# Attention kernel with block transposes through DRAM: the moved blocks come back in two halves, and slots of the schedule are shifted

## The chip, the cores and the metric

The kernel runs on one core of one Trainium2 chip. The metric is the time of one execution on the device in microseconds (us), given as the median of several runs. Engines are called by their names in the profile: PE (TensorE; PEld is its weight load), ACT (ScalarE), DVE (VectorE), POOL (GpSimd), and SP (SyncE), which here issues every transfer.

## The reference

Sixteen images with 512 channels and 32x32 pixels go through a group norm, an attention over the 1024 pixels with 8 heads of 64 channels, a projection and a residual.

```python
N, Cc, H, W = x.shape
S = H * W
h = _group_norm(x, norm_w, norm_b)
qkv = jnp.einsum('nchw,oc->nohw', h, qkv_w) + qkv_b[None, :, None, None]
q, k, v = jnp.split(qkv, 3, axis=1)
q = q.reshape(N, NUM_HEADS, HEAD_DIM, S)
...
attn = jnp.einsum('nhds,nhdt->nhst', q, k) * scale
attn = jax.nn.softmax(attn, axis=-1)
out = jnp.einsum('nhst,nhdt->nhds', attn, v)
out = out.reshape(N, Cc, H, W)
out = jnp.einsum('nchw,oc->nohw', out, proj_w) + proj_b[None, :, None, None]
return out + x
```

## The kernel before

**Work and steps.** An image is four pairs of heads (p = 0 to 3), a pair is 16 score tiles of 128 queries by 1024 keys. The program runs through 64 steps per image, q = 16 p + i, with one tile to a step: 1024 steps in all. Each engine has its own program, written out in a fixed order over q; semaphores tie them. Numbers are kept as two parts, hi and lo (the rest), so every product needs two or three passes.

**A tile's way.** PE makes the scores of tile i+2 in step i (`scores`, line 651, into one of two `ps_s` buffers). DVE takes their maximum in step i (`max_tile`, line 910). ACT makes the exponentials of tile i+1 in step i (`exp_tile`, line 774) into one of two buffers `prob`. The probabilities then must be transposed:

- Tiles with i%4 of 0 or 1 are transposed by PE (`transpose_p`, line 635) in steps i%4 of 0 and 1; ACT copies the hi part (line 782), DVE subtracts for the lo part (`pt_lo_tile`, line 916).
- Tiles with i%4 of 2 or 3 ("moved tiles") are transposed in blocks of 32x32 by DVE (`turn_tile`, line 922), written to DRAM (`write_turned`, line 414, 512 KB), and both tiles of a quad of steps are read back together in another order (`read_turned`, line 424: four transfers of 256 KB, one for each 32 partitions), in step 0 of the next quad, once PE has used the blocks before them. Two steps later ACT copies the hi part (`moved_hi`, line 791, two halves of 1024 columns), POOL makes the lo part (`moved_lo`, line 1172), and two steps after that PE uses them.

Every even step has a group of 16 products with V (`pv_group`, line 674): odd groups, in steps with i%4 = 0, use the moved blocks; even groups, in steps with i%4 = 2, use what PE transposed. Their sums are copied and added one step later (`o_copy`, `o_add`, line 939). The exponentials of the next tile in the same `prob` buffer wait until a moved tile is written out (semaphore `p_out`).

**Fill.** In the odd steps PE also works ahead: chunks of 12 matmuls (line 581, bank `ps_f`) for Q, K, V of the next pair (`QKV_SLOTS`, six chunks a pair) or for the projection of the image before (`PROJ_SLOTS`, eight an image). All 32 odd steps of an image hold one. A chunk needs `ps_f` free: its QKV result is taken out by ACT one step later (`qkv32`, line 803), its projection result by DVE one step later (`proj_out`, line 1016). POOL splits Q and K into hi and lo (`split_kq`, lines 1157 and 1163), and SP moves them between partitions four steps after the chunk (`copy_k`, `move_q`, lines 392 to 400). The scores of the next pair's first tile, in step 14 of a pair, need its K and the first half of its Q. The next image is normalized in `NORM_SLOTS` (DVE) and `H_SLOTS` (ACT hi, POOL lo: line 1144) and is needed by the first chunk of the next image (`h_ready`).

**SP.** SP goes through the same 64 steps; it waits on each transfer's semaphore in that order, and all behind it waits too. In step 2 of a pair it also spreads the reciprocals of the sums (`spread_r`: it writes `rT` to DRAM, line 405, waits until that has landed, and reads it twice, lines 407 and 408).

## Time and profile before

| | us |
|---|---|
| runs | 4517.58, 4525.21, 4529.32 (median 4525.21) |
| the profiled execution: its time, its span | 4544.82, 4543.0 |
| busy in the span: PE, PEld, DVE, ACT, POOL | 4087.2, 3462.9, 3098.9, 2860.5, 2885.6 |
| share of the 16 DMA engines, main queue | 74.1% of the span |
| mean granted TensorE clock | 0.971 |

The span of 4543 us over 1024 steps gives 4.44 us a step. PE is busy for 90% of the span; its idle time stands in short waits, each of which has a line in the list of waits.

### The profile page before, as it was taken

The page shows a single profiled execution, that of the slowest core. Times are in us where ns is not written, and L with a number is a line of the kernel's source. Part 1 is how long each engine was busy: PE and PEld are TensorE (multiplying, and loading weights), DVE is VectorE, ACT ScalarE, POOL GpSimd, SP SyncE. Part 2 cuts the span into 40 slices and gives each one's busy share as a digit, 9 for nine tenths or more (in the row PEclk, how much of TensorE's full clock was granted, in tenths as well). Part 3 has the DMA queues.
Part 4 walks back from the last instruction along what each step waited for, and adds up shares of the span by engine and source line. Part 5 has one row for each costly group of instructions (what it writes and reads, how often), then busy time and mean ns, then how long its engine had stood idle before and what let it go on. Part 6 is the DMA issues. An engine that isn't in the chain of part 4 may idle for free.

```text
span 4543.0 us, 74229 instructions
## 1 busy us (share of the span) xinstructions
PE 4087.2 (90%) x23168; PEld 3462.9 (76%) x23168; DVE 3098.9 (68%) x4032; ACT 2860.5 (63%) x4881; POOL 2885.6 (64%) x1738
## 2 busy tenths in 40 slices
PE   6889989999898998999989989998999989999896
PEld 5677778777777777777778777777777777777785
DVE  6666767667676666767667676676766767676674
ACT  4566666666666665666666666666666666666563
POOL 3567666666666666666666656666666666566653
PEclk9999999999999999999999999999999999999998
DMA  7767777777777777777777777777777777777675
GB/s 228 196 171 208 219 208 204 202 219 215 203 213 199 209 214 209 217 205 202 215 203 217 210 203 210 211 215 203 204 206 214 216 203 213 198 211 214 182 217 158
DMA packets 585942, 938.53 MB, mean 207 GB/s; under 512 B 46544, under 2 KB 318160, under 8 KB 585552
## 3 DMA queue, kind: packets, MB, share of 16 engines
q1 hardware_dynamic: 585552, 933.56, 74.1%
q8 instruction: 217, 3.56, 0.4%
q14 instruction: 173, 1.42, 0.1%
HBM read 521.81 MB, written 310.90 MB: 183 GB/s over the span
## 4 chain that ended last, share of the span: by engine, by line
PE 42%; DMA 27%; issue 7%; ACT 7%; SPq 6%; POOL 6%; DVE 5%; ACTq 1%; DVEq 0%; POOLq 0%
PE ps_f L581 15%; DMA pt_lo<-p_scr 14%; PE ps_o L674 12%; PE ps_s L651 9%; DMA p_scr<-prob 5%; PE ps_t L635 5%; SPq L424 4%; DMA Q<-kq 4%; ACT pt_hi L791 3%; POOL pt_lo L1172 3%; DMA r_scr<-rT 2%; DVE prob L922 2%; ACT kq L803 1%; DMA out<-res 1%; ACT prob L774 1%
## 5 line engine op out<-in xcount | busy, mean ns | idle before, releaser
L1172 POOL TENSOR_TENSOR pt_lo<-pt_lo,pt_hi 128x1024 fp32r<-128x1024 f32 x512 | 1221.5, 2386 | 851.0 <-ACT pt_hi L791 807.2
L910 DVE TENSOR_REDUCE nmax<-ps_s 128x1 f32<-128x1024 f32 x1024 | 1245.7, 1217 | 704.0 <-PE ps_s L651 660.9
L774 ACT ACTIVATE prob<-ps_s,nmax 128x1024 f32<-128x1024 f32 x1024 | 1147.2, 1120 | 660.0 <-DMA p_scr<-prob 548.1
L651 PE MATMUL ps_s<-K,Q 128*128 128x512 f32 x4096 | 1187.1, 412 | 165.1 <-DMA Q<-kq 111.9
L581 PE MATMUL ps_f<-h_hi,w_ring 128*128 128x512 f32 x3024 | 1056.8, 411 | 202.8 <-ACT kq L803 124.2
L674 PE MATMUL ps_o<-pt_hi,V 128*128 128x256 f32 x4096 | 1061.3, 295 | 39.5 <-DMA p_scr<-prob 19.0
L674 PE MATMUL ps_o<-pt_lo,V 128*128 128x256 f32 x4096 | 1034.9, 288 | 0.0
L651 PEld LDWEIGHTS ps_s<-K,Q 128*128 128x128 f32 x4096 | 737.6, 192 | 343.9 <-DMA Q<-kq 106.1
L791 ACT CAST pt_hi<-pt_lo 128x1024 fp32r<-128x1024 f32 x512 | 511.2, 1046 | 658.2 <-DMA pt_lo<-p_scr 626.6
L581 PEld LDWEIGHTS ps_f<-h_hi,w_ring 128*128 128x128 f32 x3024 | 582.0, 192 | 391.6 <-ACT kq L803 168.1
L674 PEld LDWEIGHTS ps_o<-pt_hi,V 128*128 128x128 f32 x4096 | 803.0, 196 | 61.4 <-DMA p_scr<-prob 22.9
L674 PEld LDWEIGHTS ps_o<-pt_lo,V 128*128 128x128 f32 x4096 | 803.7, 196 | 11.1
L916 DVE TENSOR_TENSOR pt_lo<-ps_t,pt_hi 128x512 fp32r<-128x512 f32 x1024 | 658.0, 683 | 190.5 <-ACT pt_hi L782 189.2
L782 ACT CAST pt_hi<-ps_t 128x512 fp32r<-128x512 f32 x1024 | 553.1, 593 | 249.8 <-PE ps_t L635 246.2
L922 DVE STREAM_TRANSPOSE prob<-prob 128x1024 f32<-128x1024 f32 x512 | 628.0, 1227 | 2.5
L581 PE MATMUL ps_f<-h_lo,w_ring 128*128 128x512 f32 x1512 | 601.7, 398 | 0.0
L635 PEld LDWEIGHTS ps_t<-ident,prob 128*128 128x128 f32 x4096 | 482.9, 143 | 111.4 <-DVE pt_lo L916 46.7
L635 PE MATMUL ps_t<-ident,prob 128*128 128x128 f32 x4096 | 557.0, 278 | 5.0 <-DVE pt_lo L916 4.7
L939 DVE TENSOR_TENSOR U<-ps_o,o_tmp 64x256 f32<-64x256 f32 x512 | 215.6, 421 | 475.7 <-ACT o_tmp L815 232.4
L1180 POOL TENSOR_TENSOR U<-U,R 128x1024 f32<-128x1024 f32 x64 | 153.5, 2398 | 351.3 <-DVE U L939 344.1
L1163 POOL TENSOR_TENSOR K<-kq,K 64x512 fp32r<-64x512 f32 x252 | 329.6, 1308 | 17.3
L1163 POOL TENSOR_TENSOR kq<-kq,Q 64x512 f32<-64x512 f32 x256 | 327.7, 1280 | 17.5
(99 smaller groups left out, 3612.0 us busy)
## 6 DMA issues: line engine op xcount, KB each, us to landing
p_scr<-prob SPq DMA_DIRECT2D x512, 512.0 KB, 3.7
pt_lo<-p_scr SPq DMA_DIRECT2D x1024, 256.0 KB, 4.8
w_ring<-w_scr SPq DMA_DIRECT2D x251, 512.0 KB, 3.7
K<-K SPq DMA_DIRECT2D x256, 256.0 KB, 5.9
x_t<-x SPq DMA_DIRECT2D x64, 512.0 KB, 4.9
Q<-kq SPq DMA_DIRECT2D x256, 128.0 KB, 4.4
R<-r_scr SPq DMA_DIRECT2D x128, 256.0 KB, 3.9
res<-x SPq DMA_DIRECT2D x120, 256.0 KB, 3.6
```

The costliest lines, as they stand in the source:

```text
L581: last = nc.tensor.matmul(bank, w(wh, k), mov[:, k, cols], start=(j == 0), stop=(j == len(steps) - 1))
L635: last = nc.tensor.transpose(ps_t[:, cols], prob[:, i % 2, cols], ident[:])
L651: last = nc.tensor.matmul(ps_s[:, i % 2, half * HALF:(half + 1) * HALF], Q[:, par, hd, t * P128:(t + 1) * P128], keys, start=(hl == 0), st ...
L674: last = nc.tensor.matmul(ps_o[:, 0:GW], V[:, par, t, g // 4, :], probs, start=(t == 0 and j == 0), stop=(t == ST - 1 and j == 1))
L774: nc.scalar.activation(prob[:, i % 2, :], ps_s[:, i % 2, :], ACT.Exp, bias=nmax[:, i % 2:i % 2 + 1], accum_out=rsum[:, par, i:i + 1]).then ...
L782: nc.scalar.copy(pt_half(pt_hi, i, half), ps_t_half(half)).then_inc(pt_hi_done, 1)
L791: nc.scalar.copy(moved_half(pt_hi, half), moved_half(pt_lo, half).bitcast(fp32)).then_inc(moved_hi_done, 1)
L910: nc.vector.tensor_reduce(nmax[:, i % 2:i % 2 + 1], ps_s[:, i % 2, :], AX, ALU.max, negate=True).then_inc(max_done, 1)
L916: nc.vector.tensor_tensor(pt_half(pt_lo, i, half), ps_t_half(half), as32(pt_half(pt_hi, i, half)), ALU.subtract).then_inc(pt_lo_done, 1)
L922: nc.vector.transpose(prob[:, i % 2, :], prob[:, i % 2, :]).then_inc(turned, 1)
L1163: ins = nc.gpsimd.tensor_tensor(lo, kq32[rows[hd], half, :], hi[hd].bitcast(fp32), ALU.subtract)
L1172: nc.gpsimd.tensor_tensor(moved_half(pt_lo, half), moved_half(pt_lo, half).bitcast(fp32), moved_half(pt_hi, half).bitcast(fp32), ALU.subtr ...
```

## The change

There are six edits. They compute the same thing.

1. The moved blocks come back in two halves. The scratch `p_scr` gets eight planes of 128 columns in place of four of 256, so a write goes out in pieces of 512 bytes (before 1024), and a read comes in pieces of 1024 bytes (before 2048) and is eight transfers of 128 KB. SP issues the first four when PE is halfway through the odd group (new semaphore `half_pv_done`) and the others when the group is done. The keys of moved tiles are ordered by halves to match.
2. ACT copies half 0 at the end of step i%4 = 2, behind `qkv32`, and half 1 in the next step, behind the exponentials.
3. DVE transposes the blocks of tile i+1 in step i, behind the maximum of tile i+2.
4. PE's wait for `p_out` of the second moved tile is before the fourth of the eight key blocks of an odd group (before: before the last).
5. The chunks for the next image's first pair move from steps 49 to 59 to steps 45 to 55, the projection chunks from 45, 47 to 57, 59; the residual is loaded in the chunk's own step, not one before. `VT_SLOTS` follow.
6. `H_SLOTS` close up (40 to 43), and two of the four lo parts there go from POOL to DVE (`h_lo_tile`).

```diff
-QKV_SLOTS = [b + 2 * c for b in (1, 13, 29, 49) for c in range(CHUNKS)]
-VT_SLOTS = [b + 7 + 2 * j for b in (1, 13, 29, 49) for j in range(PIECES)]
-PROJ_SLOTS = [25, 27, 41, 43, 45, 47, 61, 63]
+QKV_SLOTS = [b + 2 * c for b in (1, 13, 29, 45) for c in range(CHUNKS)]
+VT_SLOTS = [b + 7 + 2 * j for b in (1, 13, 29, 45) for j in range(PIECES)]
+PROJ_SLOTS = [25, 27, 41, 43, 57, 59, 61, 63]
...
-H_SLOTS = [40, 42, 44, 46]
+H_SLOTS = [40, 41, 42, 43]
...
-    p_scr = nc.dram_tensor("p_scr", [GRP // 2, QUADS, P128, 2, S // QUADS], fp32, kind="Internal").ap()
+    p_scr = nc.dram_tensor("p_scr", [GRP // 2, 2 * QUADS, P128, 2, P128], fp32, kind="Internal").ap()
...
         def moved_half(pt, half):
-            return moved(pt, slice(half * ST // 2, (half + 1) * ST // 2)).rearrange("p q t s -> p q (t s)")
+            return pt[:, 1].rearrange("p t s -> p (t s)")[:, half * S:(half + 1) * S]
...
-            def read_turned(k, pv):
-                if pv is None:
-                    sp.wait_ge(p_out[1], 16)
-                else:
-                    sp.wait_ge(pv_done, pv)
-                for j in range(QUADS):
-                    sp.dma_start(pt_lo[j * SQ:(j + 1) * SQ, 1].rearrange("p t s -> p (t s)")
-                                 .rearrange("p (a f) -> p a f", a=QUADS).bitcast(fp32),
-                                 p_scr[k, j].rearrange("(a p) x f -> p a (x f)", p=SQ)).then_inc(pt_in[j], 16)
+            def read_turned(k, products):
+                for half in range(2):
+                    if products is None:
+                        sp.wait_ge(p_out[1], 16)
+                    else:
+                        sp.wait_ge(half_pv_done if half == 0 else pv_done, products[half])
+                    for j in range(QUADS):
+                        dst = moved_half(pt_lo, half)[j * SQ:(j + 1) * SQ].rearrange("p (a f) -> p a f", a=QUADS)
+                        sp.dma_start(dst.bitcast(fp32), p_scr[k, half * QUADS + j].rearrange("(a p) x f -> p a (x f)", p=SQ)
+                                     ).then_inc(pt_in[half][j], 16)
...
-                    if (c := proj_at(q + 1, has_prev, has_next)) is not None:
+                    if (c := proj_at(q, has_prev, has_next)) is not None:
                         load_res(n - 1, c)
...
-                    if g % 2 == 1 and t == ST - 1 and not (...):
+                    if g % 2 == 1 and t == ST // 2 - 1 and not (...):
                         pe.wait_ge(p_out[1], 16 * moved_group(P, 2 * g) + 32)
...
+                    if g % 2 == 1 and t == ST // 2 - 1:
+                        last.then_inc(half_pv_done, 1)
                 last.then_inc(pv_done, 1)
...
-                    elif i % 2 == 0 and i > 2:
-                        moved_hi(P, i // 4 - 1, None if at_first(P) and i == 6 else product_count(P, i - 2))
+                    elif i % 2 == 1 and i > 3:
+                        moved_hi(P, i // 4 - 1, 1, None if at_first(P) and i == 7 else product_count(P, i - 3))
...
                         qkv32(n * PAIRS + j[0], j[0] % PAIRS, j[1])
+                    if i % 4 == 2 and i > 2:
+                        moved_hi(P, i // 4 - 1, 0, None if at_first(P) and i == 6 else product_count(P, i - 2))
...
-                    if by_moves(i):
-                        turn_tile(P, i)
                     if i + 2 < TILES:
                         max_tile(P, i + 2)
                     elif p < PAIRS - 1 or has_next:
                         max_tile(P + 1, i + 2 - TILES)
+                    if by_moves(i + 1):
+                        turn_tile(P, i + 1)
...
+                        if (k := found(H_SLOTS, q - 1)) is not None and k < 2:
+                            h_lo_tile(n + 1, k)
```

What the edits do to the order of an engine is seen best in its list of instructions. These are ACT's rows before, in the first image, from step 18 (i = 2 of the second pair) to the first row of step 20. `L774` is the exponentials, `L791` with x2 the copies of both moved halves, `L803` the result of a chunk, `L815` the copy of a product.

```order
L774 ACTIVATE prob,rsum<-ps_s,nmax 128x1024
L791 CAST pt_hi<-pt_lo 128x8x128 x2
L803 ACTIVATE v<-ps_f,b_qkv 128x512
L774 ACTIVATE prob,rsum<-ps_s,nmax 128x1024
L815 COPY o_tmp<-ps_o 64x256
L774 ACTIVATE prob,rsum<-ps_s,nmax 128x1024
```

The same stretch of ACT after the change (line numbers are those of the changed file: 780, 796, 808, 820):

```order
L780 ACTIVATE prob,rsum<-ps_s,nmax 128x1024
L808 ACTIVATE v<-ps_f,b_qkv 128x512
L796 CAST pt_hi<-pt_lo 128x1024
L780 ACTIVATE prob,rsum<-ps_s,nmax 128x1024
L796 CAST pt_hi<-pt_lo 128x1024
L820 COPY o_tmp<-ps_o 64x256
L780 ACTIVATE prob,rsum<-ps_s,nmax 128x1024
```

The chunk's result now goes ahead of both copies, and the second copy has gone behind the next exponentials. The other place is DVE. These are its rows before, from step 21 (i = 5 of the same pair) to step 23: `L910` is the maximum, `L916` the lo part of a tile that PE transposed, `L939` the sum of a product, `L927` a lo part of V, `L922` the block transpose.

```order
L910 TENSOR_REDUCE nmax<-ps_s 128x1
L916 TENSOR_TENSOR pt_lo<-ps_t,pt_hi 128x4x128 x2
L939 TENSOR_TENSOR U<-ps_o,o_tmp 64x4x2x32
L927 TENSOR_TENSOR V<-ps_o,V 128x4x64
L922 STREAM_TRANSPOSE prob<-prob 128x1024
L910 TENSOR_REDUCE nmax<-ps_s 128x1
L922 STREAM_TRANSPOSE prob<-prob 128x1024
L910 TENSOR_REDUCE nmax<-ps_s 128x1
```

And after the change (lines 920, 932, 926, 949, 937):

```order
L920 TENSOR_REDUCE nmax<-ps_s 128x1
L932 STREAM_TRANSPOSE prob<-prob 128x1024
L926 TENSOR_TENSOR pt_lo<-ps_t,pt_hi 128x4x128 x2
L949 TENSOR_TENSOR U<-ps_o,o_tmp 64x4x2x32
L937 TENSOR_TENSOR V<-ps_o,V 128x4x64
L920 TENSOR_REDUCE nmax<-ps_s 128x1
L932 STREAM_TRANSPOSE prob<-prob 128x1024
L920 TENSOR_REDUCE nmax<-ps_s 128x1
```

The first block transpose of a quad has passed the lo part, the sum and the part of V. The second stands where it stood, between the two maxima; it only goes ahead of what follows the maximum in its step, such as `proj_out`.

## Rows read from the trace of the kernel before

The step numbers named with the groups are those of one image, the eighth, which begins at 1999.65 us.

**Rows 1.** The page: busy times by engine, and the main transfer queue.

```profile
PE 4087.2 (90%) x23168; PEld 3462.9 (76%) x23168; DVE 3098.9 (68%) x4032; ACT 2860.5 (63%) x4881; POOL 2885.6 (64%) x1738
...
q1 hardware_dynamic: 585552, 933.56, 74.1%
```

**Rows 2.** The chain of waits, whole span: total us, times, longest us.

```profile
ACT pt_hi L791 <- DMA pt_lo<-p_scr: 626.6, 245, 6.4
ACT prob L774 <- DMA p_scr<-prob: 548.1, 291, 5.9
...
PE ps_f L581 <- ACT kq L803: 124.2, 100, 5.0
PE ps_s L651 <- DMA Q<-kq: 111.9, 32, 7.8
PE ps_f L581 <- ACT v L803: 78.5, 60, 2.8
PE ps_s L651 <- ACT prob L774: 50.3, 72, 3.8
...
PE ps_o L674 <- POOL pt_lo L1172: 11.3, 10, 4.3
```

**Rows 3.** Stretches: steps 2-4, steps 50-52, steps 26-28; length, then busy us.

```profile
2008.98:2022.28 13.30, 10.73 (x66) 9.11 (x64) 6.29 (x6) 6.37 (x10) 8.58 (x6) 1.00 0.61 183
...
2214.45:2226.44 11.99, 10.51 (x65) 9.10 (x64) 6.28 (x6) 5.42 (x9) 7.64 (x5) 1.00 0.73 219
2116.44:2127.00 10.56, 10.56 (x69) 9.53 (x68) 8.62 (x11) 7.04 (x12) 6.81 (x4) 1.00 0.92 272
```

**Rows 4.** Timeline, steps 58 and 59: ACT, then PE (start, length, idle before).

```profile
2250.16 2.00 ACT L791 CAST pt_hi<-pt_lo 128x1024 fp32r<-128x1024 f32 x2 [2.19 <-DMA pt_lo<-p_scr]
...
2252.80 0.50 PE L581 MATMUL ps_f<-h_hi,w_ring 128*128 128x512 f32 x1 [0.68 <-ACT kq L803]
```

**Rows 5.** Timeline, steps 2 to 4: three issues of SP, then ACT.

```profile
2010.06 0.38 SPq L414 DMA_DIRECT2D p_scr<-prob  x1
...
2015.36 0.48 SPq L407 DMA_DIRECT2D R<-r_scr  x1
...
2016.60 0.52 SPq L414 DMA_DIRECT2D p_scr<-prob  x1
...
2021.02 1.11 ACT L774 ACTIVATE prob<-ps_s,nmax 128x1024 f32<-128x1024 f32 x1 [3.27 <-DMA p_scr<-prob]
```

**Rows 6.** Timeline, steps 57 and 58: DVE, then PE's even product group.

```profile
2247.24 0.41 DVE L927 TENSOR_TENSOR V<-ps_o,V 128x256 fp32r<-128x256 f32 x1
2247.57 1.23 DVE L922 STREAM_TRANSPOSE prob<-prob 128x1024 f32<-128x1024 f32 x1
...
2248.90 0.28 PE L674 MATMUL ps_o<-pt_hi,V 128*128 128x256 f32 x1
```

**Rows 7.** Timeline, POOL, steps 2 to 8: first and last of 10 groups.

```profile
2013.17 2.36 POOL L1172 TENSOR_TENSOR pt_lo<-pt_lo,pt_hi 128x1024 fp32r<-128x1024 f32 x1 [7.30 <-ACT pt_hi L791]
...
2035.97 2.37 POOL L1172 TENSOR_TENSOR pt_lo<-pt_lo,pt_hi 128x1024 fp32r<-128x1024 f32 x1 [0.16 <-POOL pt_lo L1172]
```

**Rows 8.** Timeline, steps 61 and 62: SP's issues, then PE's scores.

```profile
2259.61 1.75 SPq L424 DMA_DIRECT2D pt_lo<-p_scr  x4
2261.47 0.49 SPq L399 DMA_DIRECT2D Q<-kq  x1
...
2267.03 1.19 PE L651 MATMUL ps_s<-K,Q 128*128 128x512 f32 x4 [2.65 <-DMA Q<-kq]
```

**Rows 9.** Issues: KB each, median us from issue to landing.

```profile
p_scr<-prob SPq DMA_DIRECT2D x512, 512.0 KB, 3.7
...
w_ring<-w_scr SPq DMA_DIRECT2D x251, 512.0 KB, 3.7
```

**Rows 10.** Timeline, steps 42 and 43: DVE's projection result, then PE's next chunk.

```profile
2185.67 0.72 DVE L1016 SCALAR_TENSOR_TENSOR res<-ps_f,b_p,res 128x512 f32<-128x512 f32 x1
...
2187.07 0.39 PE L581 MATMUL ps_f<-a_hi,w_ring 128*128 128x512 f32 x1
```

70 lines of the change are left out of this document (38 added, 32 removed).

## Prediction

> **What bounds the kernel now.** I read the page first: PE is busy for 90% of the span, the others for 63 to 68%, and the main transfer queue holds the DMA engines for 74.1% [rows 1]. So PE's program sets the time, and what can be won is its idle time. The second view is therefore the chain of waits. PE waits for ACT to take a chunk out of `ps_f` for 124.2 + 78.5 = 202.7 us, for Q to arrive 111.9 us in 32 waits, and for exponentials 50.3 us [rows 2]. The third view, stretches of three steps cut at the starts of PE's scores, says what a quad costs without waits: steps 26 to 28 take 10.56 us with PE busy throughout, while the same three steps at the start of a pair take 13.30 us in the first pair and 11.99 us in the last [rows 3]. The fourth view, the timeline, gives the mechanism of the biggest wait: ACT stands 2.19 us until the moved blocks have landed, copies them for 2.00 us, and only then takes the chunk, for which PE then stands 0.68 us more [rows 4]. ACT's stand for these blocks sums to 626.6 us over 245 of 256 quads, and its wait for the written tiles to 548.1 us [rows 2].
>
> **The change part by part.** The sum is made against the profiled execution, 4544.82 us around a span of 4543.0. That is 20 us above the median of the runs; I carry the difference over, not the total.
>
> *Q of the next image's first pair.* Of the two Q waits an image has, one is at step 62. SP issues Q behind a block read (2259.61, 1.75 us) at 2261.47, in step 61, and PE resumes at 2267.03, idle 2.65 us [rows 8]. The chunk moves from step 57 to 53, so SP moves Q in step 57, and it has four steps of 4 us for what takes 6 us now. This wait goes whole: half of 111.9, **-55 us**. The other, in the first pair, stays: its slots don't move.
>
> *Chunks ahead of the copies.* Twelve chunks an image are taken out in a step i%4 = 2, three to a pair. Behind the change the result comes 0.1 to 0.3 us after the matmuls, so this wait (202.7 us) goes as such; the question is which wait is next. In the first quad of each pair it is SP: it writes tile 2 (2010.06), spreads the reciprocals, for which it stands until 2015.36, and writes tile 3 only at 2016.60; the exponentials for which that buffer is needed start 4.42 us later, at 2021.02 [rows 5]. PE's step 5 began at 2022.28 in that pair: the chain already ended there with the chunk's wait inside it. The change brings the first block transpose forward by the lo part and the sum, but `r_copy`, the chain's second input, comes one transpose (1.23 us, [rows 6]) later. Between nothing and the 2.1 us that these quads cost too much (below) I take the middle, 1.0 us. And in the first pair of an image POOL works without a gap from 2013.17 to 2038.34, ten groups, and its last group is what PE's odd products need in step 8 [rows 7]; that wait is already in the list, 11.3 us in ten places [rows 2]; the second half of the blocks reaches POOL no sooner than now, since it is behind the exponentials. That pair wins nothing until step 8. So 48 pairs by 1.0 = **-48 us**. The other eight chunks an image have no such chain. By rows 3 the first quads cost about 12.65 - 10.56 = 2.1 us too much, 64 x 2.1 = 134 us, which leaves 202.7 - 134 = 69 us for the others. They win that but for 2 us: **-67 us**.
>
> *The halves.* The first half is asked for half a product group sooner (an estimate: 1 us of a step of 4.4), and is half as long; the copy of half 0 stands at the end of its step, when it has landed. I cost the copies at nothing: they are the same 2 x 1.0 us, hidden by PE's 4.4 us steps. What is late next is POOL, which gets half 1 behind the exponentials; it takes 2.4 us for half 0 [rows 7], which covers the second copy and the exponentials ahead of it.
>
> *Exponentials.* The tile after a moved tile waits for its landing. The first of a quad is transposed behind one maximum now, not behind the lo part and the sum. PE's own wait for it is only 50.3 us [rows 2], and I take **-15 us** of that, since faster steps ask for it sooner.
>
> *What DVE's new order costs.* At an even product group PE needs the sum of the last one, and the part of V where there is one. That ends at 2247.65 and the group starts at 2248.90: 1.25 us of room, into which a transpose of 1.23 us now goes [rows 6]. Hand-over included it is late by some 0.15 us, in the 12 of 16 such steps of an image that have a V part or `r_copy` behind the sum: 12 x 16 x 0.15 = **+25 us** (29, less some where PE is late anyway). Bounds: 0, if PE is late in all; 0.6 us in each of 256 quads, +154, if DVE starts half a transpose late.
>
> *The projection result behind a transpose.* In steps i%4 = 2 `proj_out` ends at 2186.39, the next chunk starts at 2187.07: 0.68 us of room, again for 1.23 us [rows 10]. That is 0.55 us late in four places of 15 images, **+33 us**. Bounds: 0, and 1.2 us each, +72, if the residual, loaded a step later now, lands late too.
>
> *SP.* Eight issues take 3.5 us where four take 1.75 [rows 8]. Half of them go out before the group is done; what follows in SP's order (K, Q, residual) is 0.8 us later. Nothing waits for it except Q in step 14 and the loads at the turn of an image: **+12 us**. The lo parts given to DVE free POOL, and the next image's h is ready for step 45 by a small margin (POOL gets there about as late as PE): 0, bounds 0 and 1.5 us in 15 images.
>
> *Smaller pieces.* The writes have twice as many packets, and the reads too: 262,144 and 131,072 more, on 585,552 [rows 1]. No row has writes in such pieces. A write of 512 KB in pieces of 1 KB lands in 3.7 us, a load of 512 KB in pieces of 4 KB in 3.7 us too [rows 9]: at that size pieces cost nothing one can see, and I take 0. The upper bound is a cost of 0.5 us to each write, at ACT's 291 waits for one [rows 2]: +146. The Trainium skill ("DMA: Bandwidth & Descriptors", Why small descriptors are slow (HBM only)) speaks against the change here: it gives each packet a fixed overhead of three cycles, so that two of 512 bytes take 38 cycles where one of 1024 takes 35. By that, an estimate from the page, a write would take 9% longer, and the sum would be some 100 us higher if all 291 waits felt it.
>
> Sum: -55 - 48 - 67 - 15 + 25 + 33 + 12 = -115 us. Profiled execution 4430, median 4525 - 115 = **4410 us**.
>
> **The rivals.**
> *Everything is won (B).* If the chain in the first quads shortens by the full 2.1 us and DVE's order costs nothing, because exponentials are there early and the maximum is too: -55 - 203 - 15 + 12 = -261, 4264, and with half of the costs 4290 us. For it: the quad of 10.56 us ran with the DMA engines at 0.92 [rows 3]. Against: SP's stand between 2010.06 and 2015.36 is not touched.
> *Only Q is won (C).* PE waits instead for the exponentials, for POOL and for SP, as it does in the first pair. Then -55 + 70 of new waits in full, or with a part of them -10: 4500 to 4540 us. For it: 548.1 us of ACT's waits are for landings, POOL's ten groups without a gap. Here the change would not do what it does to the order.
> *Slower by DVE's order (D).* If DVE reaches the transpose before its exponentials are there, it stands, and the lo part, the sum and PE's products stand behind it. The room is 1.25 us [rows 6]; with 1.23 for the transpose each further us is paid in full, in 256 quads. At 0.45 us it eats the gain of 115, at 0.75 us the kernel is at 4410 + 192 = 4600 us. Against: in steps 57 and 58 exponentials come well ahead.
> *Slower by small pieces (E).* The fixed part of each packet doubles. The mean packet takes 0.741 x 16 x 4543 / 585,552 = 92 ns; a third of that for 393,216 more is 0.74 ms, 16% more of the DMA engines, at 90%; the writes then land 0.5 us later: 4410 + 146 = 4556 us. This is what the page named above would lead to.
>
> **How the numbers follow.** Chances: mine (A) 0.52, B 0.18, C 0.14, D 0.09, E 0.07. A's own range is 4350 to 4470, from the bounds of the terms. The forecast is A's, 4410. The range for 8 in 10 takes in A and most of B and C: 4300 to 4530. A measurement of this kernel can tell a difference of about 0.3% (14 us) from none: faster is A, B and 0.08 of C, 0.78; the same 0.05; slower 0.17.
>
> **What the profile after would show.** PE's wait for `ps_f` from ACT falls from 202.7 to under 60 us; the waits for Q number 17 or so, not 32. ACT's wait for `pt_lo<-p_scr` falls from 626.6 to under 150 us; that for `p_scr<-prob` stays over 300. The first quads of a pair take 11.5 to 13 us still. New lines: PE waits for DVE's `U`, `V` or `rT` at its even product groups, and for `res` at a chunk, 0.5 us each. If the landing of `p_scr<-prob` is above 4.2 us, or the main queue's share is above 85%, E is right; if PE waits for DVE over 120 us, D. I am wrong if the first quads are free of waits (B), or if POOL's `pt_lo` becomes PE's largest wait (C).

## The result: 1.3% faster, less than half of the forecast

The changed kernel takes 4474.53 us (median of 4 runs, 4467.55 to 4477.62) against 4527.26 us of the kernel before on the same chip, a ratio of 0.9874, interval 0.9853 to 0.9896. The forecast was 115 us of gain; 57 us came (1.26% of 4527; the ratio is taken from the means of the runs, the medians differ by 52.7). A second set on another chip gave 4489.08 us, 0.9886 (0.9852 to 0.9920). The profiled execution took 4477.62 us, its span 4475.8 us, its clock 0.969. The page of the profile after, as [rows 1]:

```profile
PE 4079.6 (91%) x23168; PEld 3479.1 (78%) x23168; DVE 3161.5 (71%) x4062; ACT 2865.5 (64%) x4881; POOL 2828.9 (63%) x1708
...
q1 hardware_dynamic: 995152, 933.63, 75.3%
```

The waits after, to be laid beside [rows 2] (total us, times, longest us):

```profile
ACT prob L780 <- DMA p_scr<-prob: 872.5, 376, 5.3
...
PE ps_o L678 <- DMA p_scr<-prob: 119.1, 63, 2.8
...
PE ps_s L655 <- DMA Q<-kq: 61.1, 17, 5.0
...
PE ps_s L655 <- ACT prob L780: 51.5, 29, 3.8
DVE res L1026 <- DMA res<-x: 45.4, 31, 3.2
PE ps_f L584 <- DVE res L1026: 42.6, 30, 2.7
...
PE ps_o L678 <- POOL pt_lo L1185: 29.0, 30, 1.6
...
ACT pt_hi L796 <- DMA pt_lo<-p_scr: 25.2, 26, 2.8
```

PE's wait for ACT at `ps_f`, 203 us, is gone, and so is ACT's stand for the blocks (626.6 to 25.2). In their place PE waits 119.1 us for the second written tile, for which it waited 19.0 us in 18 places before, and 42.6 us for projection results. Its wait for exponentials stayed (50.3, now 51.5). The landings, against [rows 9]:

```profile
p_scr<-prob SPq DMA_DIRECT2D x512, 512.0 KB, 4.1
pt_lo<-p_scr SPq DMA_DIRECT2D x2048, 128.0 KB, 3.2
w_ring<-w_scr SPq DMA_DIRECT2D x251, 512.0 KB, 3.9
```

And steps 2 to 4 and 50 to 52 of the eighth image, which starts at 1969.48 us, cut as in [rows 3]:

```profile
1978.32:1993.97 15.65, 12.04 (x66) 9.98 (x64) 6.53 (x9) 7.35 (x12) 8.18 (x6) 0.93 0.75 207
2183.24:2196.44 13.20, 10.86 (x68) 9.28 (x66) 6.09 (x8) 5.54 (x9) 7.59 (x5) 1.00 0.85 226
```

Both are longer than before (13.30 and 11.99), but one image misleads here: the eighth has a granted clock of 0.93 in the first stretch after, and over twelve images steps 2 to 4 take 14.04 us after and 14.73 before, steps 50 to 52 13.19 and 12.13. So for the rest of this document I cut every trace at PE's scores into steps and averaged each step over images 2 to 13, where the first image is 0. Each column is one execution, and executions of one kernel differ by up to 0.5% (that of "copies last" is 13 us below its kernel's median). In us, with three of the experiments below:

| steps | before | after | copies last | first four | Q between |
|---|---|---|---|---|---|
| 63 to 1 | 13.34 | 17.51 | 13.45 | 15.42 | 16.82 |
| 2-5, 18-21, 34-37 | 57.71 | 56.31 | 57.30 | 55.02 | 54.77 |
| 6 to 14 | 42.17 | 41.57 | 41.62 | 42.15 | 38.53 |
| 15 to 17 | 12.18 | 12.14 | 12.18 | 12.15 | 14.30 |
| 22-33, 38-41 | 64.35 | 61.63 | 62.30 | 62.07 | 61.55 |
| 42 to 44 | 11.49 | 14.59 | 11.71 | 11.74 | 11.86 |
| 45 to 53 | 36.85 | 37.90 | 36.45 | 36.26 | 36.53 |
| 54 to 60 | 28.02 | 26.29 | 26.08 | 26.49 | 26.36 |
| 61 and 62 | 11.55 | 7.37 | 11.73 | 10.15 | 7.70 |
| 64 steps | 277.65 | 275.31 | 272.83 | 271.45 | 268.40 |

So the Q wait's 4.2 us an image were won in steps 61 and 62, and lost again at the turn of the image (+4.2) and in steps 42 to 44 (+3.1). The first and the last image, which differ, give 17.1 and 14.8 us of the gain.

The two places in the trace after. At step 43, DVE and PE:

```profile
2151.63 2.32 DVE L1039 TENSOR_TENSOR h_lo<-x_t,h_hi 128x1024 fp32r<-128x1024 f32 x1
...
2153.88 1.21 DVE L920 TENSOR_REDUCE nmax<-ps_s 128x1 f32<-128x1024 f32 x1
2155.01 1.23 DVE L932 STREAM_TRANSPOSE prob<-prob 128x1024 f32<-128x1024 f32 x1
...
2156.17 0.70 DVE L1026 SCALAR_TENSOR_TENSOR res<-ps_f,b_p,res 128x512 f32<-128x512 f32 x1
2156.93 0.50 PE L584 MATMUL ps_f<-a_hi,w_ring 128*128 128x512 f32 x1 [2.59 <-DVE res L1026]
```

Ahead of the projection result stand a lo part of h, a maximum and a transpose, and PE waits 2.59 us. The granted clock of step 43 is 0.87 on average, 1.00 before. At the turn, SP, DVE and PE:

```profile
2236.98 0.98 SPq L439 DMA_DIRECT2D res<-x  x1
...
2242.65 0.75 DVE L1026 SCALAR_TENSOR_TENSOR res<-ps_f,b_p,res 128x512 f32<-128x512 f32 x1 [3.01 <-DMA res<-x]
...
2242.68 1.20 PE L655 MATMUL ps_s<-K,Q 128*128 128x512 f32 x4 [3.18 <-ACT prob L780]
...
2245.67 1.23 DVE L920 TENSOR_REDUCE nmax<-ps_s 128x1 f32<-128x1024 f32 x1 [2.27 <-issue]
```

The last instruction of DVE's image is the projection result of step 63. Its residual is issued at 2236.98; DVE stands 3.01 us for it, and only then goes back to the loop's start (2.27 us), where the next maximum is. But PE is late before that: it has stood 3.18 us ahead of the next image's first scores, which begin as the late residual is taken in. It did not wait for ACT there, as the row has it: the tile whose exponentials these scores need was done by 2237.85. It waited for its own jump back to the loop's start, a branch that its sequencer began right behind the first matmul of step 63's chunk. The jump before and after (ns: least, median, most; the least is the last one, which isn't taken):

```profile
L279 PEldq COMPARE_BRANCH  x14: 83/3750/4090, 607.9 to 4216.3; - x14
```

```profile
L280 PEldq COMPARE_BRANCH  x14: 83/5789/5949, 583.4 to 4164.7; - x14
```

Before, the chunk's 3 us of matmuls cover the jump, and PE stands 0.18 us on average; after, 3.06. Two things make it late. The chunk starts 0.06 us behind DVE's projection result, where there were 1.47 us of room, and the jump takes 2.04 us longer. In the kernels below its median is 3.5 to 3.9 us where DVE has its old order (and with the transpose of even steps put back), and 5.0 to 5.8 us with the new order. With the new order the last tile's write of 512 KB is issued ahead of the jump, mostly by 0.8 us; with the old one mostly behind its start. Of 208 jumps in sixteen traces, the 116 with the write 0.3 us or more ahead took 4.3 to 5.9 us, the others 3.3 to 5.1, three of them above 4.5; and the DMA engines were busy for 0.97 of the jump's first 3.4 us after, 0.49 before. That the write makes the jump longer is argued from this; no run moved the write alone.

Behind that stand the granted clock is low in most images. Step 0 of the seventh and of the eighth image, length, busy us, clock, DMA:

```profile
1691.36:1696.81 5.45, 5.45 (x29) 4.94 (x30) 3.15 (x4) 2.37 (x4) 0.18 (x1) 0.69 0.33 106
1969.48:1973.36 3.88, 3.88 (x29) 3.63 (x30) 1.50 (x2) 2.02 (x3) 0.03 (x1) 1.00 0.22 76
```

PE does the same work in both, behind a stand of 3.06 and of 3.05 us, in 5.45 us with a mean clock of 0.69 and in 3.88 us with 1.00 (the full 2.4 GHz). Nine of twelve images have the low clock there after, none before. So of the turn's +4.2 us, step 63 has +3.5 (the jump 2.0, the late start 1.4), step 0 has +1.4 (the clock), and step 1 gives 0.7 back.

### The profile page after: what moved, and what is told of

The parts are those of the page before. It is cut to its first block, busy times and chain, and to the rows that moved or that the text cites. A ratio compares the mean times of both kernels' runs of the same rounds, so it can differ in the third digit from the quotient of the medians.

```text
span 4475.8 us, 76030 instructions
## 1 busy us (share of the span) xinstructions
PE 4079.6 (91%) x23168; PEld 3479.1 (78%) x23168; DVE 3161.5 (71%) x4062; ACT 2865.5 (64%) x4881; POOL 2828.9 (63%) x1708
## 3 DMA queue, kind: packets, MB, share of 16 engines
q1 hardware_dynamic: 995152, 933.63, 75.3%
## 4 chain that ended last, share of the span: by engine, by line
PE 51%; DMA 17%; SPq 9%; POOL 8%; issue 7%; DVE 6%; ACT 1%; DVEq 0%; ACTq 0%; POOLq 0%
PE ps_f L584 17%; PE ps_o L678 14%; PE ps_s L655 13%; DMA p_scr<-prob 7%; PE ps_t L639 6%; SPq L427 6%; DMA r_scr<-rT 5%; POOL pt_lo L1185 3%; POOL K L1176 2%; DMA res<-x 2%; DMA Q<-kq 2%; DVE pt_lo L926 1%; DVE prob L932 1%; PE ps_o L629 1%; DVE nmax L920 1%
## 5 line engine op out<-in xcount | busy, mean ns | idle before, releaser
L1185 POOL TENSOR_TENSOR pt_lo<-pt_lo,pt_hi 128x1024 fp32r<-128x1024 f32 x512 | 1239.7, 2421 | 772.7 <-ACT pt_hi L796 745.4
L655 PE MATMUL ps_s<-K,Q 128*128 128x512 f32 x4096 | 1186.4, 413 | 118.2 <-DMA Q<-kq 61.1
L678 PE MATMUL ps_o<-pt_hi,V 128*128 128x256 f32 x4096 | 1091.7, 301 | 189.8 <-DMA p_scr<-prob 119.1
L584 PE MATMUL ps_f<-h_hi,w_ring 128*128 128x512 f32 x3024 | 1012.8, 396 | 1.5 <-issue 1.2
L655 PEld LDWEIGHTS ps_s<-K,Q 128*128 128x128 f32 x4096 | 750.7, 195 | 272.2 <-ACT prob L780 67.4
L926 DVE TENSOR_TENSOR pt_lo<-ps_t,pt_hi 128x512 fp32r<-128x512 f32 x1024 | 648.0, 672 | 181.9 <-ACT pt_hi L788 181.1
L584 PEld LDWEIGHTS ps_f<-h_hi,w_ring 128*128 128x128 f32 x3024 | 568.4, 188 | 117.5 <-issue 2.6
L584 PE MATMUL ps_f<-h_lo,w_ring 128*128 128x512 f32 x1512 | 589.3, 390 | 0.0
L796 ACT CAST pt_hi<-pt_lo 128x1024 fp32r<-128x1024 f32 x512 | 532.9, 1041 | 25.5 <-DMA pt_lo<-p_scr 25.2
L584 PE MATMUL ps_f<-a_hi,w_ring 128*128 128x512 f32 x960 | 340.6, 417 | 42.7 <-DVE res L1026 42.6
L1176 POOL TENSOR_TENSOR kq<-kq,Q 64x512 f32<-64x512 f32 x256 | 334.5, 1307 | 17.5
```

What stands on the lines that cost most here:

```text
L584: last = nc.tensor.matmul(bank, w(wh, k), mov[:, k, cols], start=(j == 0), stop=(j == len(steps) - 1))
L655: last = nc.tensor.matmul(ps_s[:, i % 2, half * HALF:(half + 1) * HALF], Q[:, par, hd, t * P128:(t + 1) * P128], keys, start=(hl == 0), st ...
L678: last = nc.tensor.matmul(ps_o[:, 0:GW], V[:, par, t, g // 4, :], probs, start=(t == 0 and j == 0), stop=(t == ST - 1 and j == 1))
L796: nc.scalar.copy(moved_half(pt_hi, half), moved_half(pt_lo, half).bitcast(fp32)).then_inc(moved_hi_done, 1)
L926: nc.vector.tensor_tensor(pt_half(pt_lo, i, half), ps_t_half(half), as32(pt_half(pt_hi, i, half)), ALU.subtract).then_inc(pt_lo_done, 1)
L1176: ins = nc.gpsimd.tensor_tensor(lo, kq32[rows[hd], half, :], hi[hd].bitcast(fp32), ALU.subtract)
```

## Experiments

Ratios are to the kernel before on the same chip. Theory 1 was at first that DVE's order makes the losses, the rivals the slots, the halves and PE's new wait; the theory changed on the way. Kernels stand against each other over several chips; the changed kernel itself gave 0.9874 and 0.9886 on two.

| kernel | edits of the change in it | ratio | interval |
|---|---|---|---|
| copies last | ACT's order | 0.9846 | 0.9819-0.9873 |
| slots only | slots, h on DVE | 0.9958 | 0.9942-0.9975 |
| last and slots | both of these | 0.9825 | 0.9799-0.9850 |
| no halves | these, DVE's order | 1.0065 | 1.0046-1.0084 |
| old turn | all but DVE's order | 1.0191 | 1.0174-1.0208 |
| first four | edits 1 to 4 | 0.9755 | 0.9729-0.9781 |
| halves, old order | 1, 2, 4 | 0.9949 | 0.9933-0.9966 |
| order, no halves | ACT's and DVE's order | 1.0039 | 1.0023-1.0055 |

**Residual a step earlier.**

```diff
-if (c := proj_at(q, has_prev, has_next)) is not None:
+if (c := proj_at(q + 1, has_prev, has_next)) is not None:
     load_res(n - 1, c)
```

> The changed kernel with one edit undone: SP loads the residual one step before the projection chunk again. Theory (late residual): in the changed kernel PE waits 2.6 us for DVE's projection result in step 43 and loses about 3.5 us around the turn of the image, because the residual lands late; both go, PE's wait for res falls from 42.6 to under 20 us, and the time falls by 50 to 120 us, to 4355 to 4425 us. Rival (DVE's order is what costs): the projection result still stands behind the block transpose, and the time falls by less than 20 us.

Measured 0.9796 (0.9771 to 0.9820): 0.8% better than the changed kernel, some 35 us, between what theory and rival had. The turn fell only from 17.5 to 16.6 us, steps 2 to 5 from 19.3 to 16.6, and step 43 stayed (7.75, now 7.61). The late residual costs, but it is neither what holds step 43 nor most of the turn's loss: PE still stands 2.52 us ahead of the next image, and its jump takes 5.28 us.

**The spread one step later.**

```diff
-if i == 2 and (p > 0 or has_prev):
+if i == 3 and (p > 0 or has_prev):
     spread_r(P - 1, (p - 1) % 2)
```

> The changed kernel with SP's spreading of the reciprocals moved from step 2 of a pair, between the writes of the two moved tiles, to step 3, behind the second. Theory (SP stands for the reciprocals and the second tile is written late): the first three steps from step 2 of a pair fall from 13.5 us to about 11.5, PE's wait for the written tile from 119 to under 30 us, the time by 60 to 130 us, to 4345 to 4415 us. Rival (small pieces land late, or DMA is full): the writes land as late as before, and the time moves by less than 20 us.

Measured 0.9825 (0.9799 to 0.9851), 0.5% or 22 us better than the changed kernel, not 60 to 130. PE's wait for p_scr in the odd groups is gone and each first quad is 2.1 to 2.5 us shorter, so SP's stand for the spread is what holds them. But steps 6 to 9 take 21.65 us in place of 17.76, steps 22 to 33 1.7 us more, 54 to 60 1.9 us more.

**PE's wait for the second tile, taken by SP.**

```diff
-if g % 2 == 1 and t == ST // 2 - 1 and not (...):
-    pe.wait_ge(p_out[1], 16 * moved_group(P, 2 * g) + 32)
...
 sp.wait_ge(half_pv_done if half == 0 else pv_done, products[half])
+if half == 0:
+    sp.wait_ge(p_out[1], 16 * products[0] + 16)
```

> The changed kernel with PE's wait for the written tile in the middle of an odd product group taken out; SP waits for it instead, ahead of reading the blocks back. Rival (that wait, 119 us in 63 places, is where the gain went): the time falls by 80 to 120 us. Theory (PE would wait for the exponentials of the same tile anyway, a step later): the 119 us turn up as a wait of the scores for the exponentials, and the time falls by 0 to 30 us.

Measured 0.9865 (0.9837 to 0.9893): no difference. PE's 119 us for p_scr became a wait of 157.9 us for exponentials in place of 51.5. The place of that wait is no cause; the run before this one moved what it waits for, and gained 0.5%.

**One edit alone: the copies last.**

```diff
 # ACT, step i, blocks whole, DVE's order and slots as before
-elif i % 2 == 0 and i > 2: moved_hi(...)       # ahead of qkv32
+if i % 4 == 2 and i > 2: moved_hi(...)         # behind qkv32
```

> The kernel before with one edit: ACT takes the chunk out ahead of its copies of the moved blocks, which stay together in their step. PE's wait for ACT at a chunk (202.7 us) falls under 60 us. Theory (the chunk's wait was the limit, and the first quads of a pair are limited by SP): the time falls by 60 to 130 us, to 4395 to 4465 us. Rival (everything given back to the next wait): within 20 us of the kernel before. If it falls by as much as the whole change (52 us) or more, the halves and the block transposes brought nothing in sum.

Measured 0.9846 (0.9819 to 0.9873), 70 us: this edit alone gives as much as the whole change, if not a little more (the two intervals overlap).

**The even steps' transpose behind the projection result.**

```diff
-if by_moves(i + 1): turn_tile(P, i + 1)
+if by_moves(i + 1) and i % 2 == 1: turn_tile(P, i + 1)
...
     proj_out(n - 1, c)
+if by_moves(i + 1) and i % 2 == 0: turn_tile(P, i + 1)
```

> The changed kernel with one thing put back: in even steps DVE makes the block transpose behind what follows the maximum (the projection result, proj_out), in odd steps it stays ahead. Theory 1 (the transpose ahead of proj_out makes the chunk late at the turn of the image and at step 43): the steps from 63 to 1 fall from 17.5 us by 2 to 3 us, steps 42 to 44 from 14.6 by about 1 us, the kernel is 45 to 60 us faster than the changed one, a ratio to before near 0.976. Rival (the loss there is the new slots, the residual loads or the halves): those stretches stay within 0.3 us and the ratio stays at 0.985 to 0.989.

Measured 0.9967 (0.9953 to 0.9981): 1% slower than the changed kernel, not faster. Step 43 fell from 7.75 to 5.49 us and step 63 from 7.51 to 5.82, but step 45 rose from 4.66 to 6.00, step 29 from 4.64 to 5.91, and step 1 from 4.7 to 10.6: the last tile is turned and written later, SP issues the last residual only behind that write, and DVE comes to the next image later still. The transpose ahead of proj_out does hold steps 43 and 63, but my theory that putting it behind wins anything falls here.

**Slots alone.**

```diff
-QKV_SLOTS = [b + 2 * c for b in (1, 13, 29, 49) for c in range(CHUNKS)]
+QKV_SLOTS = [b + 2 * c for b in (1, 13, 29, 45) for c in range(CHUNKS)]
-PROJ_SLOTS = [25, 27, 41, 43, 45, 47, 61, 63]
+PROJ_SLOTS = [25, 27, 41, 43, 57, 59, 61, 63]
-H_SLOTS = [40, 42, 44, 46]
+H_SLOTS = [40, 41, 42, 43]
...
+if (k := found(H_SLOTS, q - 1)) is not None and k < 2: h_lo_tile(n + 1, k)    # DVE
```

> The kernel before with the new slots alone (QKV, VT, projection, H, and the two lo parts given to DVE); no halves, no new order of DVE, ACT's copies where they were. Both theories: the second Q wait of an image goes (steps 61 to 62 from 11.5 us to 7.4), about -60 us. Theory 1 adds a small loss where DVE's lo part stands ahead of proj_out (steps 42 to 44 from 11.5 to 12.5 or 13) and none at the turn (13.3 to 14 us in steps 63 to 1): ratio 0.987 to 0.991. Rival (the slots themselves make the losses at the turn and at step 43): 42 to 44 at 14.6, 63 to 1 at 17.5, ratio about 1.00.

Measured 0.9958 (0.9942 to 0.9975), between what theory 1 and the rival had. Steps 61 and 62 fell to 7.41 us as forecast, steps 42 to 44 stayed (11.51); step 45 rose from 4.59 to 7.47 and step 52 by 1.4. What step 45 waits for, POOL first, then PE:

```profile
2197.51 2.35 POOL L1149 TENSOR_TENSOR h_lo<-R,h_hi 128x1024 fp32r<-128x1024 f32 x1 [0.16 <-POOL h_lo L1149]
...
2200.05 0.70 PE L582 MATMUL ps_f<-h_hi,w_ring 128*128 128x512 f32 x1 [2.04 <-issue]
```

The profile names no releaser for PE's 2.04 us, but POOL's last lo part of the next image's h, for which this chunk waits in the program, ends at 2199.86, and the chunk starts 0.19 us behind it.

**Slots and copies last.**

```diff
+PROJ_SLOTS = [25, 27, 41, 43, 57, 59, 61, 63]  # and the other slots as above
...
+if i % 4 == 2 and i > 2: moved_hi(...)         # ACT, behind qkv32
```

> The kernel before with the new slots and ACT's copies behind the chunk's result, both in one step; whole blocks in one read, DVE's old order. Theory 1 (halves and DVE's order brought nothing, the two other edits add up): -60 from the slots and -70 from the copies, a ratio of 0.970 to 0.974. Rival (the second half's copy behind the exponentials, or the earlier transpose, is needed for the gain to show once Q no longer stops PE): 0.984 to 0.988, as the changed kernel.

Measured 0.9825 (0.9799 to 0.9850), not 0.970 to 0.974: the slots add 0.2% to 0.9846, within what the intervals leave open.

**The change without halves.**

```diff
 # the kernel above, and on DVE
-if by_moves(i): turn_tile(P, i)                # ahead of max_tile
...
+if by_moves(i + 1): turn_tile(P, i + 1)        # behind max_tile
```

> As the kernel with slots and copies last, plus DVE's new order: it is the changed kernel without the halves, with the residual loaded one step earlier and PE's wait for the second written tile at its old place. Theory 1 (DVE's order is what costs): the losses come back, steps 63 to 1 at 16.5 to 17.5 us and 42 to 44 at 14 to 14.6, ratio 0.980 to 0.986. Theory 2 (the halves cost: eight issues of SP, writes in pieces of 512 bytes): it stays near 0.972, within 0.3% of the kernel with slots and copies last.

Measured 1.0065 (1.0046 to 1.0084): slower than expected by either theory. It has the residual and PE's wait for the second tile as before the change. Against the changed kernel an image is 6.6 us longer, and 5.2 of it stand in one step, 32, with 9.06 us against 3.88.

**Edits 1 to 4.**

```diff
-PROJ_SLOTS = [25, 27, 41, 43, 57, 59, 61, 63]
+PROJ_SLOTS = [25, 27, 41, 43, 45, 47, 61, 63]  # and all of edits 5 and 6 taken back
```

> The changed kernel with its first four edits only: halves, ACT's copies behind the chunk, DVE's transpose a step sooner, PE's wait; the slots, the residual's load and the lo parts of h are as before. Theory 1 (new slots are worth nothing here: the Q wait they save, 4.1 us an image, comes back at the chunk that needs the next image's h, 2.9 us, and in step 52, 1.4 us, and the late residual and the lo parts on DVE cost more on top): steps 61 to 62 rise to 11.5 us, 42 to 45 fall from 19.3 to 16.3, 63 to 1 from 17.5 to 13.5 or 14, ratio 0.978 to 0.983, faster than the changed kernel's 0.987. Rival (slots bring the forecast 55 us, and the losses come from the first four edits): ratio 0.995 to 1.00.

Measured 0.9755 (0.9729 to 0.9781): 1.2% faster than the changed kernel. Taking the new slots (with their late residual and the lo parts on DVE) away gains about what I had forecast that they would bring. The residual alone had 0.8%; the slots and the lo parts, then, cost 0.4% net with the first four edits, where the intervals overlap.

**The change with DVE's old order.**

```diff
+if by_moves(i): turn_tile(P, i)                # ahead of max_tile
...
-if by_moves(i + 1): turn_tile(P, i + 1)
```

> The changed kernel with DVE's old order: the block transpose of a tile in its own step, ahead of the maximum. Theory 1 (DVE's new order is what makes chunks late behind proj_out): steps 42 to 44 fall from 14.6 by 1 us or more, total 20 to 50 us faster than the changed one, ratio 0.976 to 0.983. Rival (the halves need the earlier transpose, since the write of the second tile then starts later against PE's earlier wait for it): PE's wait for p_scr in an odd group grows from 119 us to 200 or more, ratio 0.992 to 1.00.

Measured 1.0191 (1.0174 to 1.0208). The new order is worth 3.0 to 3.2% here, where I had it as a cost. PE's wait for p_scr is 146.0 us, not the 200 of the rival. A part belongs to the late residual: steps 63 to 1 take 20.3 us against 17.5, with step 1 at 10.73, as with the even steps' transpose put behind.

**All lo parts of h on POOL.**

```diff
-if (k := found(H_SLOTS, q - 1)) is not None and k < 2: h_lo_tile(n + 1, k)    # DVE
...
-if has_next and (k := found(H_SLOTS, q)) is not None and k >= 2:               # POOL
+if has_next and (k := found(H_SLOTS, q)) is not None:
```

> The changed kernel with all four lo parts of h on POOL again, slots as changed. Theory 1 (on DVE each of the two takes 1.8 us on average where it takes 0.6 to 1.2 us with POOL idle, since it stands until POOL's running operation ends, and at step 42 it stands ahead of the projection result): step 43 falls from 7.75 to 4.6 or 5.5 us, and the chunk at step 45 waits for POOL instead, from 4.7 to 7 us; sum over 42 to 45 from 19.3 to 18 or 19. Rival (POOL's part of h is the limit in both): 42 to 45 at 20 us or more, total 10 to 30 us slower than the changed kernel.

Measured 0.9993 (0.9983 to 1.0003). Step 43 is at 4.60 us, as theory 1 has it, but steps 44 and 45 take 6.64 and 7.50: 42 to 45 are 21.8 us, as the rival has it, and the kernel is 1.1% slower than the changed one, more than the rival's 10 to 30 us. At step 44 it is the moved tiles' lo parts that stand behind POOL's work of h: PE's wait for `pt_lo` is 74.4 us, 29.0 in the changed kernel. With the two lo parts on DVE h is ready for step 45 (4.66 us), but then it is step 43 that pays. (A lo part of h takes 1.20 us or more on DVE in the traces, not the 0.6 that the expectation names.)

**Halves with the old order; the new order with whole blocks.** Both on the old slots, so that with "copies last" and "first four" they fill a table of two by two. "Halves" stands for edit 1 with what goes with it, ACT's second copy a step later and PE's earlier wait.

```diff
 # first: edits 1 to 4
+if by_moves(i): turn_tile(P, i)                # ahead of max_tile
-if by_moves(i + 1): turn_tile(P, i + 1)
...
 # second: copies last
-if by_moves(i): turn_tile(P, i)
+if by_moves(i + 1): turn_tile(P, i + 1)        # behind max_tile
```

> Slots, residual and lo parts as before, ACT's copies behind the chunk, blocks in halves, but DVE's old order (the first four edits without the third). Theory 1 (halves and DVE's earlier transpose pay only together: with halves PE waits for the second written tile at the fourth of eight key blocks, and the old order turns that tile too late): PE's waits for p_scr in the odd groups rise from 90 us to 130 or more and the ratio is 0.990 to 1.00, well above the 0.9755 of the first four edits. Rival (the loss seen with the old order came from the late residual at the turn of the image alone, 3 to 6 us an image): ratio 0.975 to 0.982.

> The kernel before with ACT's copies behind the chunk and DVE's new order, blocks whole, slots as before. Theory 1 (with whole blocks POOL makes both lo parts back to back in steps 30 and 31, and DVE, which now gets to its small operations of the norm behind the transpose, stands at each until POOL's operation ends): step 32 takes 8 to 9 us where it takes 4.5 without the new order, the norm's coefficients cost DVE 4 us an image more, and the ratio is 0.992 to 1.000, slower than 0.985 with the copies alone. Rival (that loss belongs to the new slots): step 32 under 5 us, ratio 0.975 to 0.985.

| | old order | new order |
|---|---|---|
| whole blocks | 0.9846 | 1.0039 |
| halves | 0.9949 | 0.9755 |

Each of the two edits costs by itself, 1.0 and 1.9%, and together they gain 0.9%. Both corners have ratios in the range of theory 1, but PE's wait for p_scr with the old order is 110.3 us, not 130 or more. The second kernel's loss is mostly one place: step 32 takes 9.30 us, 4.53 with the copies alone. DVE, then POOL, step 30, then PE in step 32:

```profile
2136.06 2.36 DVE L1001 TENSOR_TENSOR gvar<-gvar,grs 128x4 f32<-128x4 f32 x1
2138.45 0.17 DVE L1002 TENSOR_SCALAR gvar<-gvar 128x4 f32<-128x4 f32 x1
2138.66 2.29 DVE L1003 TENSOR_TENSOR gvar<-grs,gvar 128x4 f32<-128x4 f32 x1
```

```profile
2136.00 2.40 POOL L1172 TENSOR_TENSOR pt_lo<-pt_lo,pt_hi 128x1024 fp32r<-128x1024 f32 x1 [1.92 <-ACT pt_hi L791]
2138.56 2.37 POOL L1172 TENSOR_TENSOR pt_lo<-pt_lo,pt_hi 128x1024 fp32r<-128x1024 f32 x1 [0.16 <-POOL pt_lo L1172]
```

```profile
2144.32 0.58 PE L674 MATMUL ps_o<-pt_hi,V 128*128 128x256 f32 x1 [3.37 <-DVE U L939]
```

A DVE operation on four elements a partition takes 2.36 us, and it ends when POOL's does (2138.42 and 2138.40). The next two of DVE and POOL end together again (2140.95 and 2140.93). Of the 112 such operations of the whole run 58 take over 0.6 us, and each of them ends within 0.03 us of an operation of POOL. The seven operations of `coefficients` have POOL's two lo parts over them and take 6.59 us on average from the first's start to the last's end, 2.41 before the change, so the maximum and the sum of step 31 come 4 us late, and PE waits 3.37 us for that sum. The Trainium skill ("SBUF — State Buffer", SBUF: two separate sides) states this as a rule: VectorE operations with two SBUF inputs, or in a mode that uses two ports, and GpSimd share a port pair, which the one that starts first holds for a whole instruction. The trace agrees: six of the seven have two SBUF inputs, the seventh is L1002, and DVE's `pt_lo` and `U`, which read PSUM, keep 0.68 and 0.42 us under POOL's operations. Behind PE's stand the clock is low here too: 0.78 in step 32, in all twelve images.

**The norm's small operations first.** The test of that reading:

```diff
 # DVE, step 30 of "order, no halves"
+coefficients(n + 1)
 max_tile(P, i + 2)
 turn_tile(P, i + 1)
...
-coefficients(n + 1)
```

> The kernel with copies last, DVE's new order, whole blocks and old slots (ratio 1.004), with one thing moved: in step 30 DVE makes the seven small operations of the norm's coefficients first, ahead of the maximum and the transpose, when POOL is between operations. Theory 1 (in that kernel DVE stands behind POOL's two lo parts there, 62 us in all): the coefficients' extra time falls from 62 us to under 20, step 32 falls from 9.3 to 4 to 5.5 us, less 1 us given back, 55 to 70 us in all, ratio 0.988 to 0.993. Rival (what delays step 32 is the new order's transposes themselves): step 32 stays above 8 us, ratio within 0.3% of 1.004.

Measured 0.9841 (0.9821 to 0.9862), 2.0% or 90 us below the 1.0039 of the kernel without the edit: even more than expected. Step 32 takes 3.78 us in place of 9.30. One of the seven in the kernel without and in the kernel with the edit (busy us, mean ns):

```profile
L1002 DVE TENSOR_SCALAR gvar<-gvar 128x4 f32<-128x4 f32 x16 | 30.5, 1907 | 0.5
```

```profile
L1002 DVE TENSOR_SCALAR gvar<-gvar 128x4 f32<-128x4 f32 x16 | 2.7, 171 | 0.6
```

With them out of POOL's way, DVE's new order with whole blocks is as good as the old (0.9846), and the halves are worth 0.9% on it. The halves seem to pay by another way than I had thought: the second half goes to POOL behind the exponentials, so POOL's two operations stand apart, and with edits 1 to 4 the seven operations of DVE take 2.99 us from end to end, not 6.59. That is read from the traces; no run moved POOL's operations alone.

For the other corner, halves with the old order, the trace shows the place, not a tested cause. SP, first pair:

```profile
2003.28 5.56 SPq L427 DMA_DIRECT2D pt_lo<-p_scr  x8
2008.96 0.39 SPq L415 DMA_DIRECT2D p_scr<-prob  x1
```

The eight reads take SP 5.56 us, the first moved tile is written behind them, and step 3 takes 7.79 us in place of 3.99, step 4 6.28 in place of 5.66 at a clock of 0.67. ACT's wait for written tiles is 1136.5 us in that kernel, 821.2 with the new order.

**Q between the halves.** In edits 1 to 4 SP moves Q behind eight reads, a step later. The edit puts its first half between the fourth and the fifth read, and with that a step sooner; the run does not tell the two apart.

```profile
2205.11 3.65 SPq L427 DMA_DIRECT2D pt_lo<-p_scr  x8
2208.87 0.49 SPq L400 DMA_DIRECT2D Q<-kq  x1
```

```diff
 for half in range(2):
+    if half == 1 and between is not None:
+        between()          # move_q of the chunk of step q - 3, its first half
```

> The first four edits, and SP moves the first half of Q between the four issues for half 0 and the four for half 1, a step sooner than before. Theory 1 (Q stands in SP's queue behind eight issues of 3.65 us; the split on POOL is done 1.4 us before): the two Q waits of an image become shorter by 1 us each, PE's wait for Q falls from 93 us to about 60, the kernel is 10 to 30 us faster than with four edits, ratio 0.969 to 0.975. Rival (POOL's split is the limit, and SP standing for it makes the second half of the blocks late): ratio 0.976 to 0.985 and PE's wait for POOL's pt_lo above 60 us.

Measured 0.9611 (0.9577 to 0.9645): 4366.87 us against 4542.83, and against 4489.08 of the changed kernel on the same chip. This version beats both kernels. PE's wait for Q falls from 92.6 to 13.3 us:

```profile
PE ps_s L657 <- DMA Q<-kq: 13.3, 17, 2.4
```

Steps 13 and 14 take 8.50 us in place of 13.14 (15 and 16 take 2.1 of it back), 61 and 62 take 7.70 in place of 10.15. This is the gain for which the slots were moved, without their price, and it takes the Q wait in the first pair too, which I had called out of reach. What is left at the turn is the jump (5.25 us) and the low clock behind it, 0.69 in step 0 in all twelve images: 16.8 us against 13.3 before.

**Q between, and the spread later.**

```diff
-if i == 2 and (p > 0 or has_prev):
+if i == 3 and (p > 0 or has_prev):
     spread_r(P - 1, (p - 1) % 2)
```

> The kernel with the first four edits and Q between the halves (ratio 0.961), and the spread of the reciprocals one step later on SP, behind the second written tile. Theory 1 (the first quads of the pairs gain 2 us each, and give most of it back in later steps, as on the changed kernel, where it brought 0.5%): ratio 0.953 to 0.960. Rival (all of it is given back, since POOL's work and the division a few steps later are what sets these stretches): within 0.3% of 0.961, steps 6 to 9 longer by what steps 2 to 5 gain.

Measured 0.9611 (0.9593 to 0.9628). The rival holds: steps 2 to 5, 18 to 21 and 34 to 37 gain 5.9 us together, and 6 to 9, 22 to 33, 38 to 44 and 54 to 60 take 7.8 more; only the turn and steps 50 to 53 keep what they gain.

**The changed kernel again**, without an edit, beside these runs.

> The changed kernel itself once more, on the chip of these runs, as the level for the others: a ratio of 0.985 to 0.990 to the kernel before, whatever the theory.

It gave 0.9886, as told above.

## Why the prediction was wrong

By its steps, in us, the measured ones as the table by steps times 14 images. They add up to -33; with the first and the last image (-32) they make 65 of the 67 us between the two profiled executions.

- *Q of the next image's first pair, forecast -55.* The wait went whole (17 waits, 61.1 us; steps 61 and 62: -58). **The step that failed is that its slots cost nothing**: "the next image's h is ready for step 45 by a small margin: 0, bounds 0 and 1.5 us in 15 images". On slots alone step 45 lost 2.9 us. In the changed kernel, with two lo parts of h on DVE, step 45 is in time, and steps 42 to 44 lost 3.1 in its place: +43. Against edits 1 to 4 the slots, the residual and the lo parts won 2.8 us an image in steps 61 and 62 and lost 2.9 in steps 42 to 44, 2.1 at the turn and 1.6 in steps 45 to 53. Taking them back gained 1.2%, 54 us: a forecast gain of 55 was a loss of about that, some 35 of it by the late residual.
- *The turn and the projection result, forecast +33 +12.* I had four places at 0.55 us, and up to 1.2 with a late residual. The turn alone lost 4.2 us an image, +58, and not where I had it: PE's jump back, which I had not priced, took 2.0 us more and was no longer covered, and the clock fell behind it. The late residual is 0.9 us of the turn by its run, and 2.8 in steps 2 to 5. At step 43 PE waited 2.59 us, for a lo part of h as well as for the transpose.
- *Chunks ahead of the copies, forecast -48 in first quads and -67 elsewhere.* The wait of 203 us went in full, and the one edit gave 70 us. In the changed kernel the first quads of the pairs kept little: step 3 fell from 7.91 to 4.36 us, steps 2, 4 and 5 rose by 0.4, 2.4 and 0.6. What is next is SP's spread, as I had written, but with its full size; moving it gained 0.5% on the changed kernel and nothing on the best one. The first three of these quads gained 1.4 us an image and the fourth (steps 50 to 53) lost 1.3: together -1. Elsewhere, where I had -67, -15 and +25, steps 6 to 14, 22 to 33, 38 to 41, 45 to 49 and 54 to 60 gave 5.3 us an image, -75.
- *Exponentials, forecast -15.* PE's wait for them didn't fall: 50.3 us before, 51.5 after.
- *DVE's new order, forecast +25.* PE's waits for DVE's U and V are 24.5 us, as forecast (8.1 before). But as a price of the edit this was wrong in sign: together with the halves it gains 1.9%. Its true cost was not at the product groups but at the turn, where steps 63 to 1 take 15.42 us with edits 1 to 4 and 12.95 with the old order, and, with whole blocks, at the norm.
- *The halves, forecast 0.* They gain 0.9% with the new order, and cost 1.0% with the old.
- *Smaller pieces, forecast 0.* Right within little: a write lands in 4.1 us, not 3.7, and the queue's share is 75.3%, under both marks that I had set. The writes of kernels with whole blocks landed in 3.5 to 4.5 us, so other things move it as much. The packets took 3366 us of each DMA engine's time before (74.1% of 4543.0) and 3370 after (75.3% of 4475.8), with 1.7 times as many of them: neither E's 16% nor the 9% a write that the prediction estimated is to be seen in that sum.
- *The rivals.* None was it: C had PE wait for POOL (29.0 us, small), D for DVE (67 us with the projection results), E for slow writes. The time lies 5 us beyond the slow end of A's range (4350 to 4470), inside the range for 8 in 10.

What I overlooked is common to these: I priced each edit by PE's wait that it takes away, and checked one successor. h at step 45 and the norm behind POOL are work of the next image, the last residual is work of the one before, and the jump belongs to none; all run beside the image timed.

## What to carry to other kernels

Before moving a consumer earlier, follow its producer to its end in the trace; a margin that one can't show as a gap in a row is no margin. Look at the loop's jump as at any instruction: ask what covers it. Where one edit sets when the next engine works, test edits in twos: here each of a pair cost 1 to 2% and both together gained. And look at what stands in a queue in front of the late transfer before rescheduling the work: putting Q between two groups of reads gave 1.4%, moving the chunks 0.4% alone and a loss in the whole change.

## What the runs showed of the hardware

- DVE operations of 0.16 us on 128x4 took up to 2.4 us under a POOL operation, each ending with it; moving seven of them ahead gained 2.0% of the kernel. A lo part of h took 1.2 us on DVE, and 2.32 at step 43. POOL is held too: its `pt_lo` took 3.08 us beside that lo part, 2.4 alone.
- DVE's way back to the loop's start took 2.3 us at the turn (2.27 `issue` in the row above). With the last tile turned later and the residual late it was on the path: step 1 took 10.6 us.
- PE's jump back to the loop's start took 3.75 us before and 5.79 after (medians of 14), longer in the traces where a write of 512 KB had been issued just ahead of it. It begins while the last chunk's matmuls are still queued, so it costs nothing where they cover it: PE stood 0.18 us before and 3.06 after.
- Behind a stand of PE of 3.06 us the mean granted clock was 0.69 in the next step, so part of it ran at the lower of its two levels, and the same matmuls took 5.45 us in place of 3.88. Behind one of 3.05 us it stayed at 1.00.
